# The batch pass of a graph network: inner norm by VectorE statistics, or by products on TensorE

**Trace summary.** One profiled execution on the slowest core, in us unless ns is written; L12 is line 12 of the kernel. 1 busy time (PEld: TensorE's weight loads), 2 busy tenths in 40 slices (PEclk: granted clock), 3 DMA queues, 4 the chain that ended last, 5 costly groups with the idle time before them and its releaser, 6 DMA issues. The chain is left out here.

```text
span 7783.6 us, 161431 instructions
## 1 busy us (share of the span) xinstructions
PE 5113.3 (66%) x26904; PEld 3919.8 (50%) x26905; DVE 4743.0 (61%) x16746; ACT 3527.1 (45%) x9746; POOL 4732.5 (61%) x5243
## 2 busy tenths in 40 slices
PE   5777763668766676888886676567644466566565
PEld 2333322558755565555555566554133355555555
DVE  7888885775477785334333498345888644444444
ACT  2666650005500485222234476334577655555333
POOL 3777762772377324777751122775488777777777
PEclk9888876779978898889889899778755577777667
DMA  1222224558655895333334498456645444444566
GB/s 48 79 78 80 77 78 118 156 158 248 207 154 158 252 337 173 94 93 93 94 98 138 155 323 281 145 160 197 216 170 173 141 145 154 135 154 151 170 202 193
DMA packets 911456, 1220.96 MB, mean 157 GB/s; under 512 B 201617, under 2 KB 518612, under 8 KB 911334
## 3 DMA queue, kind: packets, MB, share of 16 engines
q1 hardware_dynamic: 597542, 699.95, 28.4%
q0 software_dynamic: 196288, 453.49, 19.1%
q10 hardware_dynamic: 117504, 66.35, 2.9%
HBM read 715.24 MB, written 504.56 MB: 157 GB/s over the span
## 5 line engine op out<-in xcount | busy, mean ns | idle before, releaser
L1338 POOL DMA_INDIRECT ring<-table,staged x1568 | 1557.0, 993 | 476.1 <-issue 400.9
L1414 PE MATMUL ps<-ring,hot 128*128 x6272 | 1244.1, 372 | 824.0 <-DVE hot L1377 616.8
L1414 PEld LDWEIGHTS ps<-ring,hot 128*128 128x128 f32 x6272 | 1120.6, 273 | 947.9 <-issue 945.5
L1377 DVE TENSOR_TENSOR hot<-iota,rel_dst 128x512 f32<-128x512 f32 x588 | 406.4, 691 | 826.4 <-POOLq L1318 651.3
L1114 POOL DMA_INDIRECT ring<-table,staged x784 | 749.9, 956 | 238.4 <-issue 198.8
L1173 PE MATMUL ps<-ring,hot 128*128 x3136 | 607.7, 362 | 433.4 <-POOLq L1094 299.6
L1173 PEld LDWEIGHTS ps<-ring,hot 128*128 128x128 f32 x3136 | 541.0, 258 | 500.4 <-issue 498.2
L1797 POOL DMA_DIRECT2D table<-out x294 | 158.8, 540 | 895.2 <-ACT out L2033 339.2
L1154 DVE SCALAR_TENSOR_TENSOR acc<-acc,keep_now,ps 128x128 f32<-128x128 f32 x1568 | 535.2, 341 | 238.0 <-PE ps L1173 230.2
L670 POOL DMA_INDIRECT rec_src<-staged_src,place x392 | 377.8, 964 | 231.1 <-issue 130.7
L1198 ACT COPY rel_now<-rel_dst 128x8 f32 (+1 forms) x200 | 39.5, 197 | 1020.3 <-DVE acc L1154 952.4
(11 more groups left out here) (407 smaller groups left out, 12947.1 us busy)
## 6 DMA issues: line engine op xcount, KB each, us to landing
seed<-table SPq DMA_DIRECT2D x392, 256.0 KB
h<-table SPq DMA_DIRECT2D x294, 256.0 KB
table<-out POOLq DMA_DIRECT2D x294, 256.0 KB
agg<-acc SPq DMA_DIRECT2D x784, 64.0 KB
agg<-acc ACTq DMA_DIRECT2D x784, 64.0 KB
agg<-agg SPq DMA_DIRECT2D x196, 256.0 KB
residual<-y POOLq DMA_DIRECT2D x196, 256.0 KB
x<-residual SPq DMA_DIRECT2D x196, 256.0 KB
```

The costliest lines, as they stand in the source:

```text
L1338: pool.indirect_dma_start(ring[:, q * D:(q + 1) * D], None, table, bass.IndirectOffsetOnAxis(ap=staged[:, b, q:q + 1], axis=0)).then_inc(k ...
L1377: ins = dve.tensor_tensor(hot[:, q:q + HALF, :], k.iota[:, :].unsqueeze(1).to_broadcast([P, HALF, P]), k.rel[o][:, bass.ds(step + q, HALF) ...
L1414: pe.matmul(flat[:, bass.ds(banks[q], D)], hot[:, region * REGION + q, :], ring[:, bass.ds(slots[q], D)], start=False, stop=True, skip_gro ...
```

**Old kernel.**

| what | before |
|---|---|
| median of three runs | 7804.65 us (7804.23 to 7806.59) |
| the profiled execution: its time, its span | 7785.19 us, 7783.6 us |
| busy share of the span: TensorE, VectorE, ScalarE, GpSimd | 66%, 61%, 45%, 61% |
| batch pass: first and last start of the first GpSimd part | 5574.2 us, 6156.1 us |
| busy in 100 us of the batch pass (5700 to 5800 us): TensorE, VectorE, ScalarE, GpSimd | 46.38, 83.45, 75.43, 86.76 us |
| granted TensorE clock in the same 100 us | 0.57 |

**Computes.**

```
    out = jax.nn.elu(out)
    mu = out.mean(axis=0)
    var = out.var(axis=0)
    out = (out - mu) * jax.lax.rsqrt(var + EPS) * bn_gamma + bn_beta
    m = out.mean(axis=-1, keepdims=True)
    v = out.var(axis=-1, keepdims=True)
    out = (out - m) * jax.lax.rsqrt(v + EPS) * ln_gamma + ln_beta
    return out
...
    x = x + _L2_gnn_ref(h, edge_index, edge_weight, ...)
    h = jnp.maximum(_layernorm(x, axis=-1), 0.0)
    x = x + _L3_gnn_ref(h, edge_index, L3_gnn_W, L3_gnn_b)
```

**Modification.** The batch scale and shift become one VectorE operation with per-partition factors on the transposed tile, read from PSUM. TensorE multiplies that tile by a centring matrix (identity less 1/128), ScalarE squares the result, and TensorE sums the squares by a column of 1/128: the variance. Another product, with the transposed tile as its weights, takes it back to node rows, centred and multiplied by gamma (`centre_g`). VectorE then multiplies by the inverse root and adds the residual in one operation for each tile. The VectorE statistics of the inner norm, its application on ScalarE, and the products with gamma and with the batch scale go.

```diff
@@ -186,7 +186,10 @@
     k.wa = sb("w_a", [P, 1])
     k.bf = sb("b_f", [P, 1])
     k.b = {n: sb("b_" + n, [P, GT, D]) for n in
-           ("b0", "b1", "u", "gcn", "ln_g", "ln_b", "g2", "bn_a", "bn_b")}
+           ("b0", "b1", "u", "gcn", "ln_g", "ln_b", "g2")}
+    k.bn_cols = sb("bn_cols", [P, 2])
+    k.centre, k.centre_g = sb("centre", [P, P]), sb("centre_g", [P, P])
+    k.share = sb("share", [P, 1])
     k.b_row = {n: sb("b_" + n, [P, D]) for n in ("g0", "g1")}
     k.g_all = sb("w_g_all", [P, P])
     k.bn_rows = sb("bn_rows", [1, 2, D])
@@ -2215,10 +2218,12 @@
                 c.wait()
                 dve.tensor_tensor(factor[:, 1, :], k.bn_rows[:, 1, :], sq[:, :], ALU.subtract
                                   ).then_inc(rows_ready, 1)
+                dve.memset(k.share[:, :], 1.0 / D)
+                c.mark(dve.tensor_scalar(k.centre[:, :], k.ident[:, :], -1.0 / D, None, ALU.add))
+                c.wait()
+                dve.tensor_tensor(k.centre_g[:, :], k.centre[:, :], k.b["ln_g"][:, 0, :], ALU.mult)
                 dve.wait_ge(spread, 1)
-                for n, name in enumerate(("bn_a", "bn_b")):
-                    for t in range(GT):
-                        dve.tensor_copy(k.b[name][:, t, :], k.ps[:, 2, n * D:(n + 1) * D])
+                dve.tensor_copy(k.bn_cols[:, :], k.ps[:, 2, 0:2])
                 k.dve_chain.advance(c.n)
 
             @block.scalar
@@ -2229,28 +2234,34 @@
             @block.tensor
             def _(pe):
                 pe.wait_ge(rows_ready, 1)
-                pe.matmul(k.ps[:, 2, 0:2 * D], ones[:, :], factor[:, :, :].rearrange("p n d -> p (n d)"),
-                          start=True, stop=True).then_inc(spread, 1)
+                for n in range(2):
+                    mm = pe.matmul(k.ps[:, 2, n:n + 1], factor[:, n, :], ones[:, 0:1], start=True, stop=True)
+                mm.then_inc(spread, 1)
 
 
 def batch_pass(k, o, x, x_out, out):
 
     nc, s = k.nc, k.s
     STORE = 7
+    B_E, B_C, B_VAR, B_U, B_H, B_OUT = 0, 1, 2, 4, 6, 7
     counted = s.all + [signal for pair in k.norm_signals for signal in pair]
     k.top = max(signal.base for signal in counted)
     with ExitStack() as ctx:
-        eb, xb, yb, ob, zb, tb = (ring_buffer(k, ctx, n) for n in ("o", "x", "y", "out", "z", "table"))
-        o_t = pair_buffer(k, ctx, "out_t")
-        inner, outer = Norm(k, ctx, 0), Norm(k, ctx, 1)
+        eb, xb, et, yb, hb, zb, tb = (ring_buffer(k, ctx, n) for n in ("o", "x", "o_t", "y", "h", "z", "table"))
+        square, h_t = pair_buffer(k, ctx, "square"), pair_buffer(k, ctx, "h_t")
+        root, rstd = (ctx.enter_context(nc.sbuf_tensor(k.name(n), [P, RING, GT], F32)) for n in ("in_root", "in_rstd"))
+        outer = Norm(k, ctx, 1)
         stores = [(tb, out), (zb, x_out)]
         block = ctx.enter_context(nc.Block())
+
+        def variances(t):
+            return k.ps[:, B_VAR + t.b, 0:GT]
 
         @block.sync
         def _(sp):
             def load(t):
 
-                sp.wait_ge(s.h_ready.sem, t.slot_before)
+                sp.wait_ge(s.in_t.sem, t.slot_before)
                 sp.wait_ge(s.x_ready.sem, t.slot_before)
                 sp.sem_inc(k.sp_pass, 1)
                 for buf, of in ((eb, o), (xb, x)):
@@ -2264,7 +2275,6 @@
             def enter(t):
                 pool.wait_ge(k.sp_dma[t.r].sem, t.landed(2))
                 pool.sem_inc(k.pool_pass, 1)
-                pool.tensor_tensor(eb[:, t.r], eb[:, t.r], k.b["bn_a"][:, :, :], ALU.mult).then_inc(s.first_add.sem, 1)
                 pool.tensor_tensor(xb[:, t.r], xb[:, t.r], k.b["ln_b"][:, :, :], ALU.add).then_inc(s.g_ready.sem, 1)
 
             def end_bias(t):
@@ -2280,91 +2290,126 @@
                 pool.sem_inc(k.pool_pass, 1)
                 for buf, to in stores:
                     pool.dma_start(rows(to, t.g * GT, GT), buf[:, t.r]).then_inc(k.pool_dma[t.r].sem, 16)
-            by_groups(k, pool, (3, end_bias), (0, enter), (STORE, store))
+            by_groups(k, pool, (4, end_bias), (0, enter), (STORE, store))
             for r in range(RING):
                 pool.wait_ge(k.pool_dma[r].sem, k.pool_dma[r].at(16 * len(stores) * (GROUPS // RING)))
 
         @block.vector
         def _(dve):
-            def shift(t):
+            def inner_inverse(t):
+                dve.wait_ge(s.exp_ready.sem, t.done)
+                dve.reciprocal(rstd[:, t.r, :], root[:, t.r, :]).then_inc(s.first_add.sem, 1)
+
+            def affine(t):
+
+                dve.wait_ge(s.in_t.sem, t.done)
+                dve.tensor_scalar(et[:, t.r].rearrange("p t d -> p (t d)"), k.ps[:, B_E, :], k.bn_cols[:, 0:1],
+                                  k.bn_cols[:, 1:2], ALU.mult, ALU.add).then_inc(s.in_copied.sem, 1)
+
+            def residual(t):
+                dve.wait_ge(s.g_ready.sem, t.done)
                 dve.wait_ge(s.first_add.sem, t.done)
-                dve.tensor_tensor(eb[:, t.r], eb[:, t.r], k.b["bn_b"][:, :, :], ALU.add).then_inc(s.second_add.sem, 1)
-
-            def inner_moments(t):
-                dve.wait_ge(s.second_add.sem, t.done)
-                inner.moments(dve, eb, t)
-
-            def gamma(t):
-                dve.wait_ge(s.h_ready.sem, t.done)
-                dve.tensor_tensor(yb[:, t.r], yb[:, t.r], k.b["ln_g"][:, :, :], ALU.mult).then_inc(s.f_ready.sem, 1)
-
-            def residual(t):
-                dve.wait_ge(s.f_ready.sem, t.done)
-                dve.wait_ge(s.g_ready.sem, t.done)
-                dve.tensor_tensor(yb[:, t.r], yb[:, t.r], xb[:, t.r], ALU.add).then_inc(s.x_ready.sem, 1)
+                dve.wait_ge(s.mm_done.sem, t.done)
+
+                dve.wait_ge(s.z_ready.sem, t.slot_before)
+                dve.wait_ge(s.q_ready.sem, t.slot_before)
+                for q in range(GT):
+                    ins = dve.scalar_tensor_tensor(yb[:, t.r, q, :], bank(k, B_U + t.b)[:, q, :],
+                                                   rstd[:, t.r, q:q + 1], xb[:, t.r, q, :], ALU.mult, ALU.add)
+                ins.then_inc(s.x_ready.sem, 1)
 
             def outer_moments(t):
                 dve.wait_ge(s.x_ready.sem, t.done)
                 outer.moments(dve, yb, t)
 
-            by_groups(k, dve, (2, gamma), (1, lambda t: inner.inverse_root(dve, t)),
-                      (3, lambda t: outer.inverse_root(dve, t)), (0, shift),
-                      (1, lambda t: inner.row_shift(dve, t, False)),
-                      (3, lambda t: outer.scale_by(dve, t, k.dinv_c[:, bass.ds(t.g * GT, GT)])),
-                      (2, residual), (3, lambda t: outer.row_shift(dve, t, True)), (0, inner_moments),
-                      (2, outer_moments), (0, lambda t: inner.mean_variance(dve, t)),
-                      (2, lambda t: outer.mean_variance(dve, t)))
+            by_groups(k, dve, (4, lambda t: outer.inverse_root(dve, t)), (3, inner_inverse),
+                      (4, lambda t: outer.scale_by(dve, t, k.dinv_c[:, bass.ds(t.g * GT, GT)])),
+                      (3, residual), (4, lambda t: outer.row_shift(dve, t, True)), (0, affine),
+                      (3, outer_moments), (3, lambda t: outer.mean_variance(dve, t)))
 
         @block.tensor
         def _(pe):
             def turn(t):
+                pe.wait_ge(k.sp_dma[t.r].sem, t.landed(2))
+                pe.wait_ge(s.in_copied.sem, t.prior)
+                for q in range(GT):
+                    mm = pe.transpose(bank(k, B_E)[:, q, :], eb[:, t.r, q, :], k.ident[:, :])
+                mm.then_inc(s.in_t.sem, 1)
+
+            def centre(t):
+                pe.wait_ge(s.in_copied.sem, t.done)
+                pe.wait_ge(s.f_ready.sem, t.prior)
+                pe.matmul(k.ps[:, B_C, :], k.centre[:, :], et[:, t.r].rearrange("p t d -> p (t d)"), start=True,
+                          stop=True).then_inc(s.w_ready.sem, 1)
+
+            def spread(t):
+
+                pe.wait_ge(s.f_ready.sem, t.done)
+                pe.wait_ge(s.exp_ready.sem, t.free)
+                for q in range(GT):
+                    mm = pe.matmul(variances(t)[:, q:q + 1], square[:, t.b, q, :], k.share[:, :], start=True,
+                                   stop=True)
+                mm.then_inc(s.u_ready.sem, 1)
+                pe.wait_ge(s.x_ready.sem, t.free)
+                for q in range(GT):
+                    mm = pe.matmul(bank(k, B_U + t.b)[:, q, :], et[:, t.r, q, :], k.centre_g[:, :], start=True,
+                                   stop=True)
+                mm.then_inc(s.mm_done.sem, 1)
+
+            def turn_normed(t):
                 pe.wait_ge(s.q_ready.sem, t.done)
-                pe.wait_ge(s.in_copied.sem, t.free)
+                pe.wait_ge(s.h_copied.sem, t.prior)
                 for q in range(GT):
-                    mm = pe.transpose(bank(k, t.b)[:, q, :], ob[:, t.r, q, :], k.ident[:, :])
-                mm.then_inc(s.in_t.sem, 1)
+                    mm = pe.transpose(bank(k, B_H)[:, q, :], hb[:, t.r, q, :], k.ident[:, :])
+                mm.then_inc(s.h_t.sem, 1)
 
```

(50 more changed lines are left out.)

**After the run.** New time over old: 0.9898, so faster.

| what | after |
|---|---|
| median | 7726.26 us (7719.65 to 7726.99); the kernel before on the same chip 7804.44 us |
| ratio to the kernel before, 95% interval | 0.9898 (0.9886 to 0.9910) |
| the profiled execution: its time, its span | 7726.52 us, 7725.0 us |
| busy share of the span: TensorE, VectorE, ScalarE, GpSimd | 69%, 59%, 44%, 59% |
| batch pass: first and last start of the first GpSimd part | 5582.7 us, 6094.0 us |

A forecast was written before the change was run, and what follows sets the result against it. TensorE was to bound the batch pass: 5.2 us per group, 5.4 with waits, instead of 6.07; over 98 groups 66 us less, about 7740 us, between 7685 and 7830 us (chances 0.76 faster, 0.06 the same, 0.18 slower).

The forecast's parts named there:

- a ring between ScalarE and VectorE set the round before: Batch pass before: ScalarE's norm waits for VectorE's shift (114.9 us), VectorE's reciprocal for ScalarE's root (97.8 us); no engine full.
- 6.07 us was one round: Batch pass before: TensorE's 989 instructions at 12 per group are 82.4 groups, 6.07 us each.
- TensorE goes to 34 instructions: Batch pass after, per group: from 12 to 34, 32 at most 128 columns wide and two of 512 for centring.
- becomes the engine that sets the round: Batch pass after: TensorE, at 5.2 us per group, sets the round.
- gets the high clock by it: Batch pass after: TensorE hardly pauses, so the high clock is expected, as in sage and attention passes (0.97 to 1.00).
- this costs 5.2 us per group: TensorE in the batch pass after: 32 x 0.127 + 2 x 0.59 = 5.2 us per group.
- waits add only 0.2 us: Batch pass after: some waits take the round from TensorE's 5.2 us to 5.4 us.
- the other engines need about 4 us per group: Batch pass after: GpSimd, VectorE and ScalarE were each put at about 4 us per group.
- The counter-case: Batch pass after: gaps keep clock near 0.57, round 9.0 us, about 8090 us; between clocks 6.5 us, 7847 us; slower 0.18.
- price of 0.8 us for a wide instruction at the low clock: Batch pass after, slow clock: two wide TensorE instructions at 0.8 us each within the round of about 9.0 us.

**Why the prediction was right in its sum.**

The main cause: in the batch pass the kernel before went round in a ring of waits between ScalarE and VectorE, of 5.65 us per group and 6.00 us in the mean. The change takes the application of the inner norm (ScalarE) and the VectorE steps around it, the batch shift among them, out of that ring and puts their work on TensorE, which had been busy 46% of the time. The round is then TensorE's own: 4.42 us where nothing disturbs it, 5.27 us in the mean. How much of the gain each removed operation carries was not run singly, but for the batch shift and the product with the layer gamma. With the batch and inner norm left out of the kernel before and nothing added, a round took 3.79 us in the mean; with the change and buffer pairs that alternate without a break 4.38 us; with the change as it is 5.27 us. So the change takes away 2.21 us per group, gives back 0.59 us, which TensorE's work costs over the kernel without the norm, and 0.89 us at the wrap of its ring of seven slots: net 0.73 us, 71 us in 97 rounds, of 78 us measured. Part of the 6.00 and 3.79 us is a wrap as well. By regular rounds alone the change goes from 5.65 to 4.42 us, and loses some of that again because its wrap costs 6.6 us in seven rounds and that of the kernel before 3.2 us.

- That a ring between ScalarE and VectorE set the round before, and no engine's total: held for the regular round. ScalarE's order of roots, norm, copies and norm has one gap, 1.12 us, in which it waits for VectorE's few steps. Leaving out the product with gamma, 107.8 us of VectorE's work, brought 13 us, and VectorE waited the longer for ScalarE's root (200.7 us for 97.8). Raising TensorE's clock from 0.57 to 0.93 by 28 added transposes per group brought nothing (ratio 1.0003). Leaving out the batch shift, which lies in the ring, brought 29 us of its 82.7, since the product with gamma then ran beside two GpSimd operations in 2.58 us and came into the ring itself. Once in seven groups TensorE was in the path before too: ScalarE waits 3.08 us for its transposes there, which run at the low clock, and the added transposes did not reach that wait.
- That 6.07 us was one round: a mean, not a round. As a mean it was good: seven steady rounds take 42.75 us, 6.1 us each. The regular one is 5.65 us; once in seven groups about 3.2 us more are paid.
- That TensorE goes to 34 instructions, becomes the engine that sets the round, and gets the high clock by it: held for the regular round. In the kernel after TensorE is busy 362.86 of 400 us at a mean clock of 0.91. In a loop over 14 groups in place of 7, which lets the pairs alternate, it was busy 400.00 of 400 us at a clock of 1.00.
- That this costs 5.2 us per group: too high. A regular round takes 4.42 us. A narrow instruction takes 0.11 us from one start to the next and not 0.127. The sage pass, one of the two that gave the price, shows the same 0.22 us for two instructions of a product; its busy time per instruction came out higher as TensorE pauses there, and an instruction that none follows at once counts to its end (four transposes 0.60 us ahead of a pause, 0.44 us in an unbroken row). The two wide ones together take 0.86 us from start to start, not 1.18, since the record of one reaches into the next.
- That waits add only 0.2 us: too low, and this is the step that failed. Per round 0.89 us come from the wrap: a ring of seven slots with pairs of buffers chosen by slot number gives slots 6 and 0 the same buffer, so TensorE pauses 3.36 us once in seven groups, and its clock is low behind the pause. Filling the pause with 31 transposes kept the clock at 1.00 and brought 32 us though the waits stayed; removing the conflict brought 86 us (7628.39 us against 7792.82 us for the kernel before, 164 us of gain where the change had 78).
- The sum came out by luck: the two errors nearly cancel. 5.4 us were forecast and 5.27 us measured (5.4 us in steady rounds), 7740 us against 7726 us. That the other engines need about 4 us per group and so do not set the round: held, and they need less. With the loop over 14 groups they are busy 79 to 80% of a round of 4.38 us, about 3.5 us.

The counter-case, a clock that stays low because the new chain leaves gaps, happened in part: 0.91 in the mean, worth 0.37 us a round. Its price of 0.8 us for a wide instruction at the low clock came from no row; behind the pause two of them took 1.71 us from start to start.

**What to carry to other kernels.**

When the three busiest engines are 74 to 86% busy and none is full, look for the ring: the one engine whose only gap is a wait for a short step of another. Then ask which removed operation lies on that ring; the busy sums tell little. Work moved to a half-idle TensorE was cheap here as long as TensorE had no pause, so ask of each pair of buffers whether it alternates at the wrap of the ring: here a ring of seven slots with pairs cost a pause, and the pause cost the clock too. Read a mean round as a mixture: windows about the length of a few rounds show whether one in seven is different. And ask of a repair that belongs to both kernels, as the longer loop does, what it would bring to the kernel before.

**What was not expected of the hardware.**

- Extra work on TensorE made the kernel faster: 31 transposes in a wait of 3.36 us, once in seven groups of the kernel after, brought 32 us, with the clock from 0.91 to 1.00. The Trainium skill's page "TensorE: Matmul & The Clock Gate", section "What's actually happening", says that "the default state is throttled, and activity releases the throttle"; the two fillings agree (0.57 to 0.93 in the kernel before, 0.91 to 1.00 in the one after).
- A product of two SBUF tensors on VectorE (128 x 512, float32) took between 0.65 and 2.73 us, according to what GpSimd did beside it, and GpSimd's addition of the layer beta 1.26 or 1.71 us. In the kernel after, where VectorE reads PSUM in its two large operations, GpSimd's addition never took more than 1.29 us.
